# Quantised layer: second pass and scaling a slot later, first product twice in 22 tiles on alternating PSUM banks

**Profile.** One profiled execution on the slowest core, in us unless ns is written; L12 is line 12 of the kernel. 1 busy time (PEld: TensorE's weight loads), 2 busy tenths in 40 slices (PEclk: granted clock), 3 DMA queues, 4 the chain that ended last, 5 costly groups with the idle time before them and its releaser, 6 DMA issues. The chain is left out here.

```text
span 2391.9 us, 38668 instructions
## 1 busy us (share of the span) xinstructions
PE 2100.5 (88%) x11874; PEld 1360.4 (57%) x11874; DVE 1698.1 (71%) x3131; ACT 1315.5 (55%) x1713; POOL 1476.8 (62%) x1187
## 2 busy tenths in 40 slices
PE   3276488999998999999999999998779999999984
PEld 2133355666665666666666666665457666666642
DVE  4575877677888767888765665554335779999988
ACT  0212245666655666656666666656312777776784
POOL 1344466767875768877655555544244778897952
PEclk9987599999999999999999999999855999999998
DMA  5555521133331222321211111111021112333335
GB/s 122 124 143 134 125 61 44 42 95 103 84 94 44 61 71 68 83 56 53 56 49 45 45 45 45 33 30 30 26 76 41 33 36 79 101 101 95 96 94 178
DMA packets 119522, 175.99 MB, mean 74 GB/s; under 512 B 25621, under 2 KB 118682, under 8 KB 118938
## 3 DMA queue, kind: packets, MB, share of 16 engines
q1 hardware_dynamic: 119322, 173.53, 27.0%
HBM read 116.24 MB, written 57.19 MB: 73 GB/s over the span
## 5 line engine op out<-in xcount | busy, mean ns | idle before, releaser
L1019 DVE SCALAR_TENSOR_TENSOR cv<-pad,taps,cv 128x448 f32<-128x448 f32 x392 | 306.3, 808 | 2.2
L1270 PE MATMUL hid_ps<-mid_y,up 98*128 98x448 f32 x672 | 287.2, 564 | 21.4 <-DVE mid_y L1062 19.1
L797 POOL TENSOR_TENSOR root<-var,consts 112x4 f32<-112x4 f32 x112 | 137.4, 1227 | 230.0 <-DVE var L1081 229.9
L1369 PE MATMUL yz_ps<-h,down 128*97 128x448 f32 x672 | 271.9, 540 | 0.0
L801 POOL TENSOR_TENSOR lo<-sq,hi 97x448 bf16<-97x448 f32 x112 | 115.7, 1033 | 170.5 <-ACT hi L879 170.5
L1160 PEld LDWEIGHTS x_ps<-consts,root 112*97 112x97 f32 x1344 | 167.0, 166 | 87.6 <-issue 61.6
L1601 DVE TENSOR_REDUCE g_top<-g_pre_ps 128x1 f32<-128x1344 f32 x105 | 163.5, 1557 | 66.5 <-PE g_pre_ps L1629 66.5
L868 ACT ACTIVATE h<-hid_ps 128x1344 f32<-128x1344 f32 x112 | 144.7, 1292 | 118.5 <-PE hid_ps L1270 117.8
L918 ACT ACTIVATE sq<-x 97x448 f32<-97x448 f32 x112 | 64.6, 577 | 262.3 <-DVE x L1127 262.3
L1160 PE MATMUL x_ps<-consts,root 112*97 112x112 f32 x1344 | 192.4, 265 | 13.7 <-POOL root L815 9.4
L1508 POOL TENSOR_SCALAR g_h_cut<-g_h 128x448 f32<-128x448 f32 x105 | 144.7, 1378 | 95.7 <-ACT g_h L1549 93.0
(11 more groups left out here) (260 smaller groups left out, 5563.7 us busy)
## 6 DMA issues: line engine op xcount, KB each, us to landing
xb<-in_x SPq DMA_DIRECT2D x112, 168.0 KB, 3.5
xc<-conv_stream SPq DMA_DIRECT2D x112, 168.0 KB
xin<-in_x SPq DMA_DIRECT2D x112, 168.0 KB
ffn_stream<-x SPq DMA_DIRECT2D x105, 168.0 KB
g_x<-ffn_stream SPq DMA_DIRECT2D x105, 168.0 KB
g_xf<-ffn_stream SPq DMA_DIRECT2D x105, 168.0 KB, 2.7
out<-g_o SPq DMA_DIRECT2D x105, 168.0 KB, 2.5
sx<-in_x SPq DMA_DIRECT2D x252, 56.0 KB, 2.0
```

What stands on the lines that cost most here:

```text
L797: tt(root3[:, :], var3[:, :], half, ALU.pow).then_inc(n3_pw, 1)
L1019: ins = stt(o, src, taps[:, k, at_:at_ + 1], o, ALU.mult, ALU.add)
L1270: last = mm(hid_ps[:, m, 0:T], up[:, 128 * m:128 * m + 128], y2[0:CX, :], start=True, stop=True)
L1369: last = mm(y_ps[0:CM, 0:T], down[:, m, :], h[:, m, :], start=(m == 0), stop=(m == HB - 1))
```

**Starting point.**

| what | us |
|---|---|
| timed, median of 3 (lowest, highest) | 2401.78 (2399.86, 2411.32) |
| the profiled execution, time | 2393.69 |
| the profiled execution, span | 2391.9 |
| busy in the span: PE / DVE / ACT / POOL | 2100.5 / 1698.1 / 1315.5 / 1476.8 |
| third phase: first instruction (memset of the ones), end | 1745.78, 2391.9 |
| first product of the phase; first product of the second pass | 1764.29; 1860.29 |

**Reference program.**

```python
def _quantize_activations_groupwise(x):
    n = x.shape[0]
    gs = n // NUM_GROUPS                 # 16 images, 5 groups: 3 images each
    xq = jnp.zeros_like(x)               # the last image stays zero
    for g in range(NUM_GROUPS):
        ag = x[g * gs:(g + 1) * gs]
        gamma = jnp.max(jnp.abs(ag))
        xq = xq.at[g * gs:(g + 1) * gs].set(jnp.clip(ag * QB / (gamma + EPS), -QB + EPS, QB - EPS))
    return xq

def _bitlinear(x, W, b):
    Wb = _binarize_weights_groupwise(W)
    y = jnp.einsum('btc,oc->bto', x, Wb) + b
    return _quantize_activations_groupwise(y)
...
h = _bitlinear(x, W1, b1)                # 96 -> 384
h = jax.nn.gelu(h, approximate=False)
out = _bitlinear(h, W2, b2)              # 384 -> 96
...
t = t + _L1_ffn_ref(_ln_t(t), ...)
```

**Change tried.** The second pass starts one slot later than before (P2 is 26 and not 25) and the final scaling two slots later (P3 is 52 and not 50), so that each has one slot more behind the group's scaling factor that it needs. For the first HEAD = 22 tiles the first product is issued twice, with the same operands and into the same bank group, and odd tiles use hid_ps and even ones pre_ps; the product of a tile there waits for the reduction of the tile before the previous one, not of the previous one. The ones are set in nine pieces of up to three tiles, one in each of the first slots, and only ScalarE, before its first write into a ring slot, waits for them.

```diff
--- before.py
+++ after.py
@@ -1402,9 +1402,11 @@
     x4_d, od, w1, w2, b2, BR = v["x4_d"], v["od"], v["w1"], v["w2"], v["b2"], v["BR"]
     K1 = CM + BR
     GN = QGROUPS * GT
-    P2 = GT + 4
-    P3 = P2 + 3 + GT + 1
+    P2 = GT + 5
+    P3 = P2 + 3 + GT + 2
     XR, YR, QR, FR, OR = 8, 3, P2 + 1, 6, P3 - P2 + 1
+    HEAD = P2 - 4
+    ONES = 3
     SLOTS = range(GN + P3 + 1)
     SQ = 7
     ctx = ExitStack()
@@ -1449,6 +1451,10 @@
         def has(n):
             return 0 <= n < GN
 
+        def first_ps(n):
+
+            return hid_ps if n < HEAD and n % 2 else pre_ps
+
         def wait(eng, s_, n):
 
             if n > 0:
@@ -1498,9 +1504,11 @@
             def _(pool):
                 tt = nc.gpsimd.tensor_tensor
                 half = const("minus_half")[0:CH, 0:NCH]
-                nc.gpsimd.memset(y_hi[C:128, :, :], 1.0).then_inc(ones_set, 1)
-                pool.wait_ge(ones_set, 1)
                 for s in SLOTS:
+                    if ONES * s < QR:
+                        wait(pool, n_pw, s - 1)
+                        nc.gpsimd.memset(y_hi[C:128, ONES * s:min(ONES * s + ONES, QR), :], 1.0).then_inc(ones_set, 1)
+                        pool.wait_ge(ones_set, s + 1)
                     n = s - P2 - 1
                     if has(n):
                         wait(pool, s_h, n + 1)
@@ -1520,12 +1528,13 @@
             @block.scalar
             def _(act):
                 ac = nc.scalar.activation
-                act.wait_ge(ones_set, 1)
                 for s in SLOTS:
                     n = s - 3
                     if has(n):
                         wait(act, n_y, n + 1)
                         wait(act, s_hid, n - QR + 1)
+                        if n < QR:
+                            act.wait_ge(ones_set, n // ONES + 1)
                         ac(y_hi[0:CM, n % QR, :], y[n % YR][:, :], ACT.Copy).then_inc(s_yhi, 1)
                     n = s - P2 - 2
                     if has(n):
@@ -1576,7 +1585,6 @@
                             dve.wait_ge(gam_s, 3 * i + 2)
                             ts(col, col, QB, None, ALU.mult).then_inc(gam_s, 1)
 
-                dve.wait_ge(ones_set, 1)
                 for s in SLOTS:
                     n = s - P2 - 3
                     if has(n):
@@ -1598,7 +1606,7 @@
                     n = s - 4
                     if has(n):
                         wait(dve, s_pre, n + 1)
-                        reduce(top1[:, (n // GT) % 2, n % GT:n % GT + 1], pre_ps[:, :, 0:T], axis=AX.XY, op=ALU.max,
+                        reduce(top1[:, (n // GT) % 2, n % GT:n % GT + 1], first_ps(n)[:, :, 0:T], axis=AX.XY, op=ALU.max,
                                apply_absolute_value=True).then_inc(s_top1, 1)
                     largest(s, 0)
                     n = s - P3
@@ -1629,7 +1637,6 @@
                         last = mm(bank[:, m, 0:T], w1[0:CM, 128 * m:128 * m + 128], y_lo[:, n % QR, :], start=False, stop=True)
                     return last
 
-                pe.wait_ge(ones_set, 1)
                 for s in SLOTS:
                     for k, g, i in scaling(s - 1):
                         rows = (128, C)[k]
@@ -1648,8 +1655,10 @@
                     n = s - 4
                     if has(n):
                         wait(pe, s_ylo, n + 1)
-                        wait(pe, s_top1, n)
-                        product1(pre_ps, n).then_inc(s_pre, 1)
+                        wait(pe, s_top1, n - 1 if n < HEAD else n)
+                        if n < HEAD:
+                            product1(first_ps(n), n)
+                        product1(first_ps(n), n).then_inc(s_pre, 1)
                     n = s - P2 - 2
                     if has(n):
                         wait(pe, s_hlo, n + 1)
```

**After the run.** Faster: a run takes 0.85% less time than it did.

The changed kernel took 2384.74 us (median of 6, 2374.13 to 2397.63), the kernel before 2401.56 us beside it (median of 6, 2399.86 to 2411.32). The ratio is 0.9915, with a 95% interval of 0.9889 to 0.9941: faster by 17 us in the medians and by 20 us by the ratio.

What follows compares the result with a forecast made beforehand. The prediction took TensorE at a granted clock of 0.50 to bound the third phase's first 96 us. Its terms, 9 + 5 + 8 - 2 = 20 us off 2401.8, gave 2381 us, between 2366 and 2400 us.

Steps and rivals of the forecast that it cites:

- the 8 us for slack: Third phase, group ends: a slot of slack at several places returns TensorE's 1.4 us idle and 1.8 us clock loss, 8 us.
- the 9 us for the first pass: Third phase, first 22 tiles: twenty slots at 3.7 us and two at 6.5 make 87 us for 96, about 9 saved.
- the clock of the first pass, together with the second bank: First pass: twelve wide products lift the clock from 0.50 and it stays; second bank takes the 1.56 us reduction off the path.
- The start, with the ones set in pieces: Start of third phase: nine pieces cost some 1.1 us instead of the 9.80 us memset, loads become the wait; 5 us saved.
- The cost of the extra slots: Third phase: the extra slots replace full slots by emptier ones and cost about 2 us.
- The way to the other side: First pass: clock stays at or returns to 0.50, 22 slots cost 47 us more, about 2438 us; chance of slower 0.08.

**Why the prediction was right, and where it was not.**

The forecast was 2381 us, between 2366 and 2400 us; the kernel took 2384.7 us. The direction and the main mechanism held. The sum held too, but in part by luck: of its four terms the 8 us for slack was not found, and the 9 us for the first pass was right only in net.

**Main cause: the clock of the first pass, together with the second bank.** The prediction said that twelve wide products in a row lift the granted clock from 0.50 to 1.00 within one or two slots, and that the second bank takes VectorE's 1.56 us reduction off the path. Together they are the main cause of the gain, 9.5 of the 14.2 us by which the profiled phase became shorter. With the doubled product and the two banks alone added to the kernel before, it took 2389.95 us for 2401.14 us, ratio 0.9947 (0.9931 to 0.9963), out of 0.9915 for the whole change. With one copy on two banks, all else of the change kept, the clock stayed at 0.50, the slot at 4.32 us and the time at 2401.2 us. With both copies on one bank the clock was 1.00, but TensorE waited for the reduction, a slot was 4.20 us and the time 2391.0 us. With both it is 3.40 us. One detail of this step was wrong: at a clock of 0.50 the next product does not wait for the reduction, as the slot is 4.32 us on one bank and on two; the reduction limits the slot only at 1.00. How much the clock is worth without the second bank stays open: nothing in the profiled phase (644.4 us for 644.8), 10 us in the timed runs (2391.0 for 2401.2).

**Its size: 9 us predicted, 9.5 us in the profile, by luck: two errors cancelled.** The slot was put at 3.7 us with some waits; it is 3.40 us, since TensorE waits for nothing there. The stretch up to the second pass fell from 96.0 to 79.4 us with this part alone. But the prediction also had the clock "stay", and it did not. At the first group's end TensorE stands 2.26 us in three waits for VectorE's largest value, and the clock was at 0.50 for 20.5 us behind it with this part alone, and for 27.4 us in the changed kernel; with this part alone the rest of the phase was 7.1 us longer than before. With both copies on one bank it fell at the same place, but for 3.4 us only. With the wait filled by two unused copies of a first product the clock stayed at 1.00 in the profile and the phase took 624.4 us for 634.4; the timed median, 2385.3 us for 2384.7, shows no gain from it. So the wait starts the fall in the profiled executions; what sets its length stays open.

**The start, with the ones set in pieces: 5 us predicted, 7.6 us in the profile.** The 9.80 us memset stood ahead of all engines; in pieces it leaves the loads as what is waited for. From the end of the second phase to the first product it was 21.0 us before and is 13.4 us now. Timed alone it gave a ratio of 0.9979 (0.9956 to 1.0003), about 5 us. The direction was right, and in the profile the term was somewhat small.

**The slack at the group ends: 8 us predicted, nothing found. This step failed.** The prediction read 1.4 us of idle and a clock of 0.91 at a group's end and expected a slot of slack ahead of the second pass and of the scaling to return them. The idle time is TensorE's wait for VectorE inside the step that turns the partitions' maxima into one largest value for the group, which stands in TensorE's program behind the group's last tile; starting the second pass or the scaling later leaves it there. With the later slots alone the wait for the largest value was 7.6 us in all, for 7.4 us before, and the time 2400.5 us for 2402.9 us, ratio 0.9990 (0.9969 to 1.0011). That interval alone leaves room for up to 7 us; that nothing came back is read from the profile, where the part of the phase behind the first pass took 531.3 us for 531.6.

**The cost of the extra slots: 2 us predicted.** With them alone the profiled phase was 4.4 us longer, since one more slot passes at half clock. In the changed kernel the extra slot falls into the stretch in which the clock is at 0.50 again: it holds twelve products and takes 6.56 us, and the first pass is 85.9 us, where it is 79.4 us with the doubled product and the two banks alone. Of this the rest of the phase gives back 3.6 us (535.1 us for 538.7). That leaves about 3 us, worked out from two profiles and not measured by itself.

Measured each by itself, the three parts change the profiled phase by -9.5 us (doubled product and two banks), -6.1 us (ones in pieces) and +4.4 us (later slots). That is -11.2 us together, where the whole change gives -14.2 us; the last 3 us are not accounted for, and two profiles of the same code differed by 1.6 us behind the first pass. The timed ratios of the three parts amount to 12.7, 5.0 and 2.4 us, 20 us together, as for the whole change, but each is uncertain by 4 to 6 us. The timed gain of 17 to 20 us is thus somewhat more than the profiled phase shows. Executions of one kernel differ by 11 us before and 23 us after, and the time up to the end of the second phase alone differed by 14 us over eight profiles, so that one profile each can't say where the last few us lie.

The way to the other side that the prediction named, a clock that stays at 0.50 and costs 47 us, did not come for the first pass. For some 27 us of the phase it did: there a slot took 6.56 us, where the prediction had worked out 6.5.

**What to carry to other kernels.**

Where TensorE seems fully busy and the granted clock reads 0.50, count what it multiplies and not its busy share: issuing a product twice can be cheaper than once if it lifts the clock, but look at which engine's step then becomes the limit: here the copy brought the slot from 4.32 to 4.20 us on one bank, and to 3.40 us on two. Before a slot of slack is spent on a wait, read whose program the wait stands in: a wait in an engine's own order is not moved by starting the consumer later. And when one execution's gain looks small, compare from the last instruction that the change can't touch.

**What the runs showed of the hardware that was not expected.**

The clock fell behind idle pieces of 1.47, 0.45 and 0.34 us within 3.5 us, and did not fall over 20 slots that each had 0.66 us of idle between runs of twelve products (both copies on one bank). The Trainium skill, "TensorE: Matmul & The Clock Gate", section "Why this matters for your kernels", warns of idle time between bursts of matmuls. The trace agrees in kind: the fall followed 2.26 us of idle time in all.

Twelve wide products in a row lifted the clock at the start of the first pass, 4.1 us after the first of them. Behind the group's end three such runs in successive slots of 6.56 us, at 1844.57, 1851.13 and 1857.69 us, did not, and only the longer unbroken run from 1864.25 us did, after 6.3 us. In the profile of the kernel before, one run of twelve from 1858.10 us was enough. With both copies on one bank the clock was down for 3.4 us behind the same waits, and back at the end of the first run of twelve. What decides between these cases was not settled.
